# An eight-core conditioned four-layer kernel: grouped convolutions as packs of 32x32 fp32 products, and layer 1's features as four column tiles

### What is the reference?

```python
def _L1_cond_ref(x, c, weight, c_weight, bias):          # x (128, 32, 512); layer 3 the same
    out = lax.conv_general_dilated(x, weight, window_strides=(1,), padding=[(4, 4)],
                                   dimension_numbers=('NCH', 'OIH', 'NCH'), feature_group_count=4)
    ctx = jnp.einsum('nd,od->no', c, c_weight)
    return out + ctx[:, :, None] + bias[None, :, None]

def _L1_ffn_ref(x, router_w, A, B):                      # 4 experts of rank 16, the best 2 of 4
    logits = flat @ router_w.T
    gates = softmax(sparse top 2 of logits)
    mid = jnp.einsum('tf,erf->ter', flat, A)
    delta = jnp.einsum('te,teo->to', gates, jnp.einsum('ter,eor->teo', mid, B) * 4.0)

def _L3_ffn_ref(input, inter_w, inter_b, output_w, output_b):   # 512 -> 2048 -> 512
    h = jax.nn.gelu(input @ inter_w + inter_b, approximate=True)
    return h @ output_w + output_b

x = x + L0_ffn(mixed by attention(x)); x = x + L1_ffn(L1_cond(x))
x = x + L2_ffn(mixed by attention(x)); x = x + L3_ffn(L3_cond(x))
```

### What was edited?

The banded weights become one fp32 block of 32x32 for each group of channels and shift (the residual is kept with the groups apart, so that a turned batch has group on partitions in 32s). One convolution stage now covers eight batches: for each shift 16 products, group g as the rows of the array and a pair of batches as its columns, each 32x32 by 256 columns in plain fp32. The splitting of windows and bands into high and low parts goes. The features of layer 1 for 128 tokens are computed as four products with 32 tokens each, side by side in the columns. The context is computed in the same packs. Stages are put in another order on all engines: the second half of layer 0's product is done two chunks at a time with the first convolution between; the splits of down piece 0 move behind layer 3's convolution, those of up piece 0 are later; the sums of layer 2's weights move from VectorE to GpSimd, and their use and some small splits move as well. The first pack of constants is loaded in two parts. Blank lines are left out of the diff.

```diff
--- before.py
+++ after.py
@@ -43,6 +43,9 @@
 HB = B // HALVES
 G = 4
 CG = C // G
+GR = P // G
+GP = G // 2
+BP = HB // G
 KW = 9
 PAD = KW // 2
 SHIFTS = 3
...
-    ("condT", B), ("W0_0", P), ("W0_2", P), ("b0_0", 1), ("b0_2", 1), ("W1_0", P), ("W1_2", P), ("b1_0", 1),
-    ("b1_2", 1), ("W2_0", MK), ("W2_2", MK), ("b2", 2 * MK), ("in_tile", T), ("place", P),
-    ("coef", ER), ("scal", ER), ("cw1", P), ("cw3", P),
-    ("fside", 1))
-FIRST_PARTS = {"first": slice(0, FIRST["cw1"].start), "third": slice(FIRST["cw1"].start, FIRST_W)}
+    ("condT", B), ("W0_0", P), ("W0_2", P), ("b0_0", 1), ("b0_2", 1), ("coef", ER), ("scal", ER), ("W1_0", P),
+    ("W1_2", P), ("b1_0", 1), ("b1_2", 1), ("W2_0", MK), ("W2_2", MK), ("b2", 2 * MK), ("in_tile", T), ("place", P),
+    ("cw1", P), ("cw3", P), ("fside", G))
+FIRST_PARTS = {"first": slice(0, FIRST["W2_0"].start), "second": slice(FIRST["W2_0"].start, FIRST["cw1"].start),
+               "third": slice(FIRST["cw1"].start, FIRST_W)}
...
+        win = sb("windows", [P, B, P + 2])
         gatedT = sb("gatedT", [P, ROWS], F32R)
         midS = sb("midT_split", [P, ROWS], F32R)
-        band = hi_lo("band", [P, 2, SHIFTS, P])
         low2 = hi_lo("lora_out", [P, LORA_W])
         ones_r = sb("ones", [P, P], F32R)
         raw = sb("piece_raw", [P, RAW_SLOTS, S, D])
...
-            return psum[:, 4 + q, :].rearrange("p (b m) -> p b m", b=NB)
+        def conv_bank(h, g):
+            return ((0, 1, 4, 5), (4, 5, 6, 7))[h][g]
+        def conv_ps(h, gp):
+            first_bank = conv_bank(h, 2 * gp)
+            return psum[:, first_bank:first_bank + 2, 0:BP * P].rearrange("p g (b m) -> p g b m", b=BP)
+        def conv_base(gp):
+            return conv_pre[:, gp].rearrange("p (g b) m -> p g b m", g=2)
...
@@ -366,6 +388,7 @@
             load_first("first")
             load_merge("merge0")
+            load_first("second")
             load_merge("merge1")
...
@@ -433,28 +456,29 @@
                 nc.gpsimd.tensor_tensor(piece["lo"][W0][:, q], raw[:, W0, q], piece["hi"][W0][:, q].bitcast(F32),
                                         ALU.subtract).then_inc(w0_lo, 1)
             pool.wait_ge(mix_ready, HALVES)
-            small_low(BANDS, *small_bands)
             pool.wait_ge(loaded["mix_b"], 16)
             mixing_products(nc.gpsimd, 1, 2).then_inc(prod2_ready, 1)
+            pool.wait_ge(bias_split, 1)
+            pool.wait_ge(bias_used, 1)
+            bias_diagonal(nc.gpsimd, "hi").then_inc(diag_hi, 1)
+            bias_diagonal(nc.gpsimd, "lo").then_inc(diag_lo, 1)
+            small_low(A2S, *small_a2)
             piece_low(W2)
-            small_low(A2S, *small_a2)
             a2 = later[:, LATER["A2"]].rearrange("p (s f) -> p s f", s=S)
             link(nc_sum(a2_sum[:], a2[:, 0], a2[:, 1], ALU.add))
             link(nc_sum(a2_sum[:], a2_sum[:], a2[:, 2], ALU.add))
             nc_sum(a2_sum[:], a2_sum[:], a2[:, 3], ALU.add).then_inc(a2_summed, 1)
-            piece_low(up_piece(0), range(2))
-            small_low(LORAS, *small_loras)
-            piece_low(up_piece(0), range(2, S))
-            pool.wait_ge(gated_done, 1)
+            small_low(B1S, *small_b1)
+            pool.wait_ge(gated_done, HALVES)
             pool.wait_ge(agg2_ready, 1)
             mixing_matrix(nc.gpsimd, 2)
-            pool.wait_ge(bias_split, 1)
-            bias_diagonal(nc.gpsimd, "hi").then_inc(diag_hi, 1)
-            bias_diagonal(nc.gpsimd, "lo").then_inc(diag_lo, 1)
-            pool.wait_ge(x2_lo, 2 * HALVES)
-            for n in range(down_piece(0), PIECES):
+            link(nc_sum(w_sum[:], raw[:, W2, 0], raw[:, W2, 1], ALU.add))
+            link(nc_sum(w_sum[:], w_sum[:], raw[:, W2, 2], ALU.add))
+            nc_sum(w_sum[:], w_sum[:], raw[:, W2, 3], ALU.add).then_inc(w2_summed, 1)
+            small_low(B2S, *small_b2)
+            for n in range(up_piece(0), PIECES):
                 piece_low(n)
         @block.tensor
...
@@ -565,33 +591,54 @@
             def do_turn(h, ready):
                 pe.wait_ge(ready, S * (h + 1))
+                if h:
+                    pe.wait_ge(conv_based, GP if ready is x1_done else T + GP)
                 for b in range(h * HB, (h + 1) * HB):
-                    last = nc.tensor.transpose(win_ps(b // NB)[:, b % NB, :], res[:, b].rearrange("p s c -> p (s c)"),
+                    last = nc.tensor.transpose(win_ps(b // NB)[:, b % NB, :], res[:, b * G:(b + 1) * G].rearrange("p g s c -> p (g s c)"),
                                                ident)
                     if b % NB == NB - 1:
                         last.then_inc(turned, 1)
-            def do_conv(layer, q, terms=(0, 1, 2)):
-                for n in terms:
-                    i, j = TERMS[n]
-                    pe.wait_ge(win_lo if j == "lo" else win_hi, T * layer + q + 1)
-                    for d in range(SHIFTS):
-                        last = product(conv_ps(q), band[i][:, layer, d, :], win[j][:, quad(q), d:d + P],
-                                       n == 0 and d == 0, n == 2 and d == SHIFTS - 1)
-                if 2 in terms:
-                    last.then_inc(convolved, 1)
-            def do_back(layer, q):
-                pe.wait_ge(conv_based, T * layer + q + 1)
-                for b in range(NB):
-                    last = nc.tensor.transpose(back_ps(q)[:, b].rearrange("p j o -> p (j o)"),
-                                               conv_pre[:, q % 2, b], ident)
+            def do_conv(layer, h):
+                pe.wait_ge(win_kept, T * layer + HT * (h + 1))
+                for d in range(SHIFTS):
+                    for g in range(G):
+                        rows = slice(GR * g, GR * (g + 1))
+                        for pair in range(G):
+                            b = h * HB + BP * pair
+                            last = product(psum[GR * pair:GR * (pair + 1), conv_bank(h, g), 0:BP * P]
+                                           .rearrange("p (b m) -> p b m", b=BP),
+                                           bands[rows, layer, d, :], win[rows, b:b + BP, d:d + P],
+                                           d == 0, d == SHIFTS - 1)
+                last.then_inc(convolved, 1)
+            def do_back(layer, u):
+                pe.wait_ge(conv_based, T * layer + u + 1)
+                for g in range(2):
+                    for b in range(BP):
+                        last = nc.tensor.transpose(back_part(u, g, b), conv_base(u % GP)[:, g, b], ident)
                 last.then_inc(conv_turned, 1)
+            def do_context():
+                for layer in range(2):
+                    cw = first[:, FIRST[("cw1", "cw3")[layer]]].rearrange("p (g f) -> p g f", g=G)
+                    for g in range(G):
+                        for pair in range(G):
+                            last = product(psum[GR * pair:GR * (pair + 1), 0, 0:2 * HALVES * G * BP]
+                                           .rearrange("p (n h g b) -> p n h g b", n=2, h=HALVES, g=G)[:, layer, :, g, :],
+                                           cw[:, g, :],
+                                           condT.rearrange("p (h q b) -> p h q b", h=HALVES, q=G)[:, :, pair, :])
+                last.then_inc(ctx_done, 1)
             pe.wait_ge(bias_kept, 1)
             for s in range(S):
-                product(psum[:, s, :], ones_r[0:2 * T], bias_rows, True, False)
+                rows8 = slice(s * P // S, s * P // S + 2 * T)
+                last = product(psum[:, s, :], ones_r[rows8], bias_rows[rows8], True, False)
+            last.then_inc(bias_used, 1)
             pe.wait_ge(loaded["xr"], 16)
             for h in range(HALVES):
                 pe.wait_ge(mix_ready, h + 1)
@@ -603,35 +650,33 @@
                     do_z0(0, k, n)
             pe.wait_ge(x_lo, S)
             pe.wait_ge(loaded["third"], 16)
-            for s in range(2):
-                last = product(psum[:, 0, s * B:(s + 1) * B], first[:, FIRST[("cw1", "cw3")[s]]], condT)
-            last.then_inc(ctx_done, 1)
+            do_context()
             for k in range(S):
-                if k == 2:
+                if k == S - 1:
                     do_turn(0, x1_done)
                 for n in range(3):
-                    do_z0(1, k, n)
-            pe.wait_ge(small_split, BANDS)
-            pe.wait_ge(filled, 5)
-            do_conv(0, 0)
-            do_conv(0, 1, (0,))
-            pe.wait_ge(ctx_kept, 1)
-            do_turn(1, x1_done)
-            do_conv(0, 1, (1, 2))
-            do_back(0, 0)
-            do_conv(0, 2, (0, 1))
-            do_back(0, 1)
-            do_conv(0, 2, (2,))
-            def do_feat(h):
-                pe.wait_ge(conv_kept, HT * (h + 1))
-                for t in range(HT):
-                    for j in range(S):
-                        last = product(feat_ps(h)[:, t, :], conv[:, j, tile(HT * h + t)],
+                    do_z0(1, k, n, range(2))
+            for k in range(S):
+                for n in range(3):
```

(193 more changed lines are left out.)

96 lines of the change are left out of this document (47 added, 49 removed).

### Where does the old version spend its time?

How to read it: one execution, slowest core, us unless ns; L and a number is a source line. 1 busy time by engine, 2 the same in 40 slices (tenths; PEclk the granted TensorE clock), 3 DMA queues, 4 the chain that set the end, 5 groups by cost and what they waited for, 6 DMA issues and landing times.

```text
span 176.3 us, 2419 instructions; the slowest of 8 cores (173.8 to 176.3 us)
## 1 busy us (share of the span) xinstructions
PE 170.9 (97%) x955; PEld 145.1 (82%) x955; DVE 71.7 (41%) x149; ACT 69.7 (40%) x130; POOL 66.4 (38%) x61
## 2 busy tenths in 40 slices
PE   7799999999999999999999999999999999999992
PEld 7546999977899989988997888888888888888881
DVE  1249846985565649776408101111011110111132
ACT  3512645437453622322496216263252732022200
POOL 2030499999350290000099507428073380000000
PEclk9969999999999999999999999999999999999998
DMA  5999987042330006000004350150600000000014
GB/s 171 236 256 347 318 295 263 6 126 115 110 128 4 0 0 238 4 0 0 0 6 123 130 223 0 33 208 0 238 0 0 0 4 0 0 0 0 0 59 178
DMA packets 4106, 16.83 MB, mean 95 GB/s; under 512 B 512, under 2 KB 1280, under 8 KB 2816
## 3 DMA queue, kind: packets, MB, share of 16 engines
q1 hardware_dynamic: 3744, 16.30, 27.7%
q10 hardware_dynamic: 352, 0.40, 0.6%
HBM read 15.64 MB, written 1.05 MB: 95 GB/s over the span
## 4 chain that ended last, share of the span: by engine, by line
PE 94%; DMA 3%; DVE 1%; issue 0%; SPq 0%; DVEq 0%
PE psum L463 89%; DMA merge_pack<-in_merge 3%; PE psum L588 2%; PE psum L569 2%; DVE rows L1221 0%; DVE merge_pack L982 0%; PE psum L639 0%; SPq L348 0%; PE psum L513 0%; DVEq L981 0%
## 5 line engine op out<-in xcount | busy, mean ns | idle before, releaser
L421 POOL TENSOR_TENSOR piece_lo<-piece_raw,piece_hi 128x512 fp32r<-128x512 f32 x36 | 47.6, 1350 | 57.3 <-ACT piece_hi L860 47.4
L1216 DVE TENSOR_TENSOR hidden_lo<-scratch,hidden_hi 128x512 fp32r<-128x512 f32 x16 | 12.8, 802 | 65.9 <-ACT hidden_hi L954 65.9
L949 ACT ACTIVATE scratch<-psum,later_pack 128x512 f32<-128x512 f32 x16 | 11.0, 689 | 45.1 <-PE psum L463 45.1
L463 PE MATMUL psum<-hidden_hi,piece_hi 128*128 128x512 f32 x64 | 25.0, 391 | 0.0
L463 PE MATMUL psum<-hidden_lo,piece_hi 128*128 128x512 f32 x64 | 24.9, 389 | 0.0
L463 PE MATMUL psum<-hidden_hi,piece_lo 128*128 128x512 f32 x64 | 24.9, 389 | 0.0
L463 PE MATMUL psum<-turned_hi,piece_hi 128*128 128x512 f32 (+1 forms) x104 | 23.1, 344 | 0.0
L463 PE MATMUL psum<-turned_lo,piece_hi 128*128 128x512 f32 (+1 forms) x104 | 22.7, 340 | 0.0
L463 PE MATMUL psum<-turned_hi,piece_lo 128*128 128x512 f32 (+1 forms) x104 | 22.7, 340 | 0.0
L860 ACT CAST piece_hi<-piece_raw 128x512 fp32r<-128x512 f32 x36 | 20.0, 619 | 3.4 <-DMA piece_raw<-in_pieces 3.4
L463 PEld LDWEIGHTS psum<-turned_lo,piece_hi 128*128 128x128 f32 x104 | 17.1, 189 | 2.2
(11 more groups left out here) (154 smaller groups left out, 237.2 us busy)
## 6 DMA issues: line engine op xcount, KB each, us to landing
piece_raw<-in_pieces SPq DMA_DIRECT2D x9, 1024.0 KB, 5.7
merge_pack<-in_merge SPq DMA_DIRECT2D x2, 512.0 KB, 6.3
rows<-in_xr SPq DMA_DIRECT2D x1, 1024.0 KB, 11.0
piece_raw<-in_w SPq DMA_DIRECT2D x2, 512.0 KB, 12.6
residual<-in_x SPq DMA_DIRECT2D x2, 512.0 KB, 14.4
lora_pack<-in_lora SPq DMA_DIRECT2D x1, 512.0 KB, 18.7
out<-rows SPq DMA_DIRECT2D x2, 256.0 KB, 2.1
bands<-in_bands SPq DMA_DIRECT2D x1, 384.0 KB, 15.6
```

Of the source, the lines that this page charges most:

```text
L421: last = nc.gpsimd.tensor_tensor(part["lo"], raw[:, n % RAW_SLOTS, q], part["hi"].bitcast(F32), ALU.subtract)
L463: return nc.tensor.matmul(dst, lhsT, rhs, start=start, stop=stop)
L949: nc.scalar.activation(hidden[:, f % 2], up_ps(f), ACT.Gelu_apprx_tanh, bias=later[:, LATER["interb"]][:, f:f + 1]).then_inc(gelu, 1)
L1216: nc.vector.tensor_tensor(hid["lo"][:, slot], hidden[:, f % 2], hid["hi"][:, slot].bitcast(F32), ALU.subtract).then_inc(hid_lo, 1)
```

### What were the times without the change?

| | |
|---|---|
| Median of 3 runs | 178.55 us (178.25 to 178.63) |
| The profiled execution | 178.1 us; span of its slowest core (core 6) 176.3 us, cores 173.8 to 176.3 us |
| TensorE (PE), busy | 170.9 us, 97%, 955 products |
| VectorE (DVE), busy | 71.7 us, 41% |
| ScalarE (ACT), busy | 69.7 us, 40% |
| GpSimd (POOL), busy | 66.4 us, 38% |
| DMA | 16.83 MB, mean 95 GB/s |
| Chain that ended last | PE 94%, DMA 3%, DVE 1% |
| Granted TensorE clock | 1.0 on cores 0 to 4, 0.987 to 0.999 on the others; 0.9 to 1.0 in the first 20 us of core 6, 1.0 after |

### What was predicted before the run?

TensorE was taken to bound the kernel from the first merge on, so waits count like work. Terms -11 + 1.5 + 5.5 + 8.8 = +4.8 us, with 0.3 off for the first load, gave about 183 us, range 176.5 to 188.5.

### Did it help?

Change in run time: +6.2%.

| | before | after |
|---|---|---|
| Median | 178.48 us (178.25 to 178.63) | 189.59 us (188.81 to 190.42) |
| Ratio | | 1.0624, 95% interval 1.0568 to 1.0681 |
| Span of the cores in the profiled execution, median (worst) | 174.7 (176.3) us | 185.25 (187.0) us |
| TensorE (PE) busy, records | 170.9 us (97%), 955 | 166.6 us (89%), 1425 |

A forecast was written before the change was run, and what follows sets the result against it.

The forecast's parts named there:

- Convolutions, four stages: Both layers' convolutions on TensorE: 72 products taking 17.0 us give way to 192 small fp32 products taking 6 us, minus 11.
- Features and context: Layer 1's features gain nothing; four times the instructions, and 32 context products instead of two, add 1.5 us.
- Waits in layer 1 and in layer 3's convolution: TensorE waits once convolution products no longer fill pauses: 5 us added in layer 1 and 0.5 in layer 3.
- Gap ahead of the first hidden tile: Before the first hidden low part: about 15.8 us of chain against some 7 us of up products, adding 8.8 us.
- The gap by the chain of copy, GpSimd, load, copy, GELU: After the last kept unit: 0.5, 5.0 to 5.7, 5.9, 2.1, about 2.0 us; about 15.8 us to the first low part.
- The packs: Convolution stages: a shift's sixteen 256-column fp32 products, about 0.42 us each, overlap in the array; four stages take 6 us.
- The features: Layer 1's features on TensorE: no gain, since 16 products already take 1.9 us for 68 columns.
- The relay of layer 1: Layer 1 passes work between engines; with only one short pack left in 3.2 us of pauses, TensorE waits 5 us more.

### Why was the prediction wrong in size, and right in direction?

The change made the kernel 6.2% slower, 189.6 us against 178.5; forecast was 183 us, with 176.5 to 188.5 as the range. **The main cause is the order of ScalarE's weight splits in front of layer 3's hidden units.** The third split there needs a load that cannot start until GpSimd has emptied the same raw slot, and the first GELU stood behind it in program order. With that one split moved behind the second GELU, and all else kept, the kernel took 0.989 of the time before instead of 1.062; with one part of the change alone put into the kernel before (ScalarE's split of down piece 0 behind layer 3's convolution), the time rose by 6.1%.

The forecast had this cause and its direction. The steps that failed are sizes of its sum: what follows the gap was put at nothing, where the halved clock cost 2.4 us; the products on hidden units were taken as unchanged, and they ran 1.9 us slower in all; and the four packed stages were put at 6 us, where they took 8.2. The gap itself was 1.1 us longer than counted.

Step by step, in microseconds of core time:

| Step | forecast | measured | from |
|---|---|---|---|
| Convolutions, four stages | -11 | -8.8 | 4 x (4.26 - 2.05) |
| Features and context | +1.5 | about -1.1 | two times 0.7 us less work for features (0.5 us of it went into waits, which the next row holds), 0.3 us more for context |
| Waits in layer 1 and in layer 3's convolution | +5.5 | +5.3 | idle time 3.9 and 1.5 us, against 0.1 before |
| Gap ahead of the first hidden tile | +8.8 | +9.2 to +10.2, median 9.9 | TensorE's longest wait, by core |
| Lower clock after the gap | none | +2.4 | twelve products in 5.26 us, and in 2.88 with the gap filled by idle products |
| Slower pace of 512-column products | none | +1.9 | from the first product on hidden units to the end, with and without the two unused tiles |

The measured terms add to 9.6, beside the 10.55 us between the medians of the spans. Of the rest, 0.3 us lies ahead of layer 0's product, which began at 20.0 us instead of 19.7 (medians); the forecast had taken 0.3 us off there, for the smaller first load.

- *The gap by the chain of copy, GpSimd, load, copy, GELU.* The links came as forecast (5.06 us for GpSimd, 5.83 for the load, 2.18 for the copies), and they are the cause of the outcome; two of them were sized too short. On core 4 it took 17.0 us from the last kept unit (82.59) to the first low part (99.54), where 15.8 had been counted: 1.06 us instead of 0.5 to GpSimd's start, and 2.8 us instead of 2.0 from the GELU to the low part, whose subtraction took 1.52 us. The load took 4.8 to 5.8 us by core, and the gap's length goes with it.
- *What was missing: the clock.* The forecast put a gap of 8.8 us into TensorE's stream and took nothing for what follows. The granted clock fell from 1.0 to 0.5 within the gap and stayed there for the first 5 us of work: twelve products took 5.26 us instead of 2.88. With the gap filled by idle products they took 2.88 us again. The Trainium skill, "TensorE: Matmul & The Clock Gate", section "HAM oscillation — how this bites in real kernels", describes this: a wait in the middle of a kernel makes the next group of products start cold; the trace agrees.
- *What was missing: the place of the tiles.* Taking out the low windows and the split bands moved the weight pieces by 14464 bytes in each partition. On every core the 24 products of a hidden tile went from 5.44 us to 5.58 or 5.60, at a granted clock of 1.0. With tiles of the same size put back unused it was 5.44; with only 128 bytes put in, also 5.44. It is shown that the place of what follows the windows changes the pace. Which of the tiles counts, and by what mechanism in the memory, was not tested.
- *The packs.* Forecast: sixteen products of a shift overlap, 1.5 us a stage. Measured 2.05 us, 43 ns for each product; 16 take 0.68 us. One by itself was not run; an estimate is 0.45 us, from the idle products that filled the gap (44 of 128 columns in 9.98 us, so 0.23 us for 128 columns). They overlap, but not in full. The forecast had 0.42 us for one, and that this is near is luck: the 836 ns that it halved is the mean of one record, on a core whose granted clock was 0.5 for part of that stage (9 to 11 us), and an fp32 product leaves two records. Its price if nothing overlaps, 0.097 us a product, is likewise that of a record. The Trainium skill, "TensorEngine Tiling (Array Packing)", section "Instruction Overhead", gives about 60 cycles for each matmul. At 2.4 GHz that is an estimate of 25 ns. The trace is below it: 21 ns for one record of the packs, and 10 ns in the context's packs, whose 64 records with 4 columns passing took 0.65 us. So issue alone does not explain the 2.05 us. What limits the packs is open, as no run changed the number of columns or the order of the products.
- *The features.* Forecast: no gain, as the same columns pass. Wrong in sign. It also took the 16 records of two token tiles for 16 products; an fp32 product leaves two records, so there were 8 of 0.22 us each. Two tiles of 128 tokens take 1.09 us as column tiles, and 1.78 as whole products in a kernel with that edit undone.
- *The relay of layer 1.* Forecast 5 us of waits once the convolution products that filled the pauses are gone: 3.9 us measured there, and 1.5 us in layer 3 where 0.5 was forecast. The largest, 1.83 us, is ScalarE keeping the last conv unit only behind the split of x2; with these two swapped it is 0.77 us.

The rest of the change was worth having. With the third split behind the second GELU and two unused tiles in the place of those taken out, the kernel took 0.9705 of the time before (0.9672 to 0.9738).

### What carries over to other kernels?

When work is moved behind other work on an in-order engine, follow each moved operation to what its inputs wait for: a copy is short, but the load, the slot and the other engine behind it were 13 us here, and everything queued after it paid. A gap of 9 to 10 us in TensorE's stream cost 2.4 us more than its length here, so price the products after it at the lower clock as well. When a change adds or drops a tile, compare the time of an untouched repeated stretch before and after; if it moved, shift the tiles by a small unused one before judging the change.

### What did the runs show of the hardware that was not expected?

- Where tiles lie changed the pace of untouched 512-column fp32r products by 2.5% (5.44 to 5.58 us for 24), with no change in instructions or granted clock. A shift of 128 bytes per partition restored it.
- Column tiles of fp32 products, 128 rows by 32 columns with 68 columns passing, took 0.034 us each (32 in 1.09 us), and the whole 128x128 ones 0.22 us (8 in 1.78 us): four in place of one took 0.6 of the time.
- In the kernel with whole feature products, the granted clock fell to 0.5 behind layer 1's waits, the longest of which was 1.8 us; TensorE had been busy for 3.2 to 3.6 of the 6 us from 42 to 48 us. On three cores it stood at 0.5 from about 49 to 54 or 55 us, on a fourth from 50 to 53, and on the other four it stayed at 1.0 with the same waits. What told them apart was not found.
